# Two-layer graph and expert network: chosen expert's products four tiles ahead, aggregation fed tile by tile, last token sum from rows

**Trace summary.** The page is one execution under the profiler, slowest core; times in us unless marked ns, Lnnn a source line. Parts: engine busy times, 40 slices in busy tenths (PEclk is TensorE's granted clock), DMA queues, the critical chain, the costliest instruction groups (busy, mean ns, idle before and its releaser), DMA issues.

```text
span 616.4 us, 11871 instructions
## 1 busy us (share of the span) xinstructions
PE 516.9 (84%) x4561; PEld 368.0 (60%) x4562; DVE 460.5 (75%) x863; ACT 334.2 (54%) x644; POOL 70.1 (11%) x83
## 2 busy tenths in 40 slices
PE   2879999877577888888899857999799985999995
PEld 1846666554366777777777633544366654676762
DVE  6798887887599888888689855786555663687771
ACT  5364555455677888887666542343422127666550
POOL 3000000000000000000000110122233330042242
PEclk9799999999979999999999958999899978899999
DMA  7950000002001111110000029100001119455211
GB/s 202 358 186 2 1 2 1 2 4 86 3 1 44 45 45 44 45 44 2 2 1 2 1 86 349 61 1 0 3 11 44 54 67 367 181 204 199 86 49 46
DMA packets 25304, 45.11 MB, mean 73 GB/s; under 512 B 6961, under 2 KB 7205, under 8 KB 25248
## 3 DMA queue, kind: packets, MB, share of 16 engines
q1 hardware_dynamic: 23264, 39.16, 18.4%
q0 software_dynamic: 1952, 5.18, 2.3%
q10 hardware_dynamic: 32, 0.01, 0.0%
HBM read 33.23 MB, written 11.95 MB: 73 GB/s over the span
## 4 chain that ended last, share of the span: by engine, by line
PE 48%; DVE 24%; issue 13%; ACT 10%; POOL 3%; DMA 1%; ACTq 0%; POOLq 0%; DVEq 0%
PE bank L1295 7%; PE bank L1628 7%; PE bank L1616 6%; PE bank L1359 5%; DVE work L1008 5%; PE bank L1318 4%; ACT mid L621 4%; PE bank L1366 3%; PE bank L1538 2%; ACT mid L519 2%; PE bank L1473 2%; PE bank L1273 2%; DVE big L903 2%; PE bank L1460 2%; POOL row L463 2%
## 5 line engine op out<-in xcount | busy, mean ns | idle before, releaser
L1460 PE MATMUL bank<-big,work 128*128 128x130 f16 x1600 | 99.0, 223 | 26.1 <-DVE work L1008 15.3
L1460 PEld LDWEIGHTS bank<-big,work 128*128 128x128 f16 x1600 | 93.5, 99 | 31.4 <-DVE work L1008 12.8
L621 ACT ACTIVATE mid<-aux,small 128x1280 f16<-128x1280 f32 x72 | 94.0, 1353 | 22.4 <-DVE work L1008 21.6
L903 DVE TENSOR_TENSOR big<-mid 128x3072 f16<-128x3072 f16 (+3 forms) x52 | 88.3, 1743 | 8.4 <-PE bank L1366 8.4
L1359 PE MATMUL bank<-big 128*128 128x160 f16 x552 | 70.9, 241 | 13.6 <-ACT mid L519 4.4
L1008 DVE TENSOR_TENSOR work<-mid 128x1280 f16<-128x1280 f16 x72 | 58.1, 820 | 13.4 <-ACT mid L621 12.5
L1359 PEld LDWEIGHTS bank<-big 128*128 128x128 f16 x552 | 43.3, 103 | 34.7 <-issue 27.6
L1538 PE MATMUL bank<-mid 128*128 128x512 f16 x200 | 47.6, 389 | 3.3 <-POOL mid L437 3.3
L519 ACT ACTIVATE mid<-bank 128x160 f32 x92 | 28.0, 304 | 39.9 <-PE bank L1366 39.8
L1473 PE MATMUL bank<-big,mid 128*128 128x260 f16 x400 | 47.1, 275 | 0.1
L519 ACT ACTIVATE big<-bank 128x160 f32 x92 | 28.0, 304 | 30.4 <-PE bank L1366 28.0
(11 more groups left out here) (283 smaller groups left out, 957.9 us busy)
## 6 DMA issues: line engine op xcount, KB each, us to landing
big<-in_L_ffn_W SPq DMA_DIRECT2D x10, 1024.0 KB, 8.6
mid<-in_L_ffn_W SPq DMA_DIRECT2D x6, 1024.0 KB, 13.5
xperm_scratch<-work SPq DMA_DIRECT2D x1, 5753.0 KB, 20.1
aux<-thr_scratch SPq DMA_DIRECT2D x8, 640.0 KB, 3.8
aux<-xperm_scratch SPq DMA_DIRECT2D x8, 523.0 KB, 3.7
row<-in_x SPq DMA_DIRECT2D x1, 2304.0 KB
aux<-in_L_gnn_Ws SPq DMA_DIRECT2D x4, 256.0 KB, 4.5
work<-in_L_gnn_W SPq DMA_DIRECT2D x1, 1024.0 KB, 13.6
```

The lines of the kernel that those rows point to most:

```text
L621: act(zmask[i % 2], thr_bc[:, h % 2, :], ACT.Sigmoid, bias=steep[:, s, h:h + 1], scale=-STEEP).then_inc(sem("z_made"), 1)
L903: return V.tensor_tensor(out.rearrange("p c (v two) -> p c v two", two=2), values.rearrange("p (v two) -> p v two", two=2).unsqueeze(1).to ...
L1460: ins = mm(acc_region(h, t), cz[:, i % RZ, t * P:(t + 1) * P], VP[:, s, part, h, :, :].rearrange("p b f -> p (b f)"), start=False, stop=s ...
```

**Starting point.**

| what | value |
| --- | --- |
| median of 3 runs | 623.2 us (620.07 to 623.27) |
| the profiled execution's own time | 618.14 us |
| its span in the profile | 616.4 us |
| mean granted TensorE clock | 0.954 |
| TensorE busy | 516.9 us (84%) |
| VectorE busy | 460.5 us (75%) |
| ScalarE busy | 334.2 us (54%) |
| GpSimd busy | 70.1 us (11%) |
| chain that ended last, by engine | PE 48%, DVE 24%, issue 13%, ACT 10%, POOL 3% |

**Task.**

```python
x = x + gat(_layernorm(x), edge_index, ...)          # attention over the edges, 8 heads
# one expert of 16 for all tokens, chosen by the mean of the normed tokens
n = _layernorm(x)
scores = softmax(mean(n, axis=0) @ Wg + bg)
e = argmax(scores); gate = scores[e]
x = x + gate * (n @ We[e] + be[e])
# graph convolution with self loops
row = concat([src, arange(n)]); col = concat([dst, arange(n)])
dis = rsqrt(segment_sum(ones, row)); norm = dis[row] * dis[col]
h = _layernorm(x) @ W.T + b
x = x + relu(segment_sum(norm[:, None] * h[row], col))
x = x + routed_ffn(_layernorm(x), Wr, br, W1, b1, W2, b2)   # each token's best expert of 8
```

**Modification.**

- `ff` is issued four tiles ahead in place of two, into four PSUM banks (2, 3, 6, 7) in place of two. `ff(2)` and `ff(3)` come before the loop.
- The aggregation waits for all `ff` results to be read (`ff_used`), since it shares banks 6 and 7, and in its first output tile for each message tile's low half by itself, in place of all ten at once.
- The last tile's part of the token sum is formed by TensorE from the rows of x with the reciprocal deviation as the moving column, and from the negated mean times it; the last tile's transposes come after the gate's products.
- 24 zero products of 400 columns are put ahead of that sum (FILL_A), and FILL, ahead of the expert's first products, goes from 14 to 6.
- The router's weight sums (`Wr` with ones) move from before the expert's products to between their blocks. VectorE's and ScalarE's work on the last tiles' transposes moves behind the gate, and GpSimd's ten additions to the diagonal of C wait for the expert's index.

```diff
--- before.py
+++ after.py
@@ -44,7 +44,8 @@
 WS = 256.0
 RZ = 4
 WARM = 8
-FILL = 14
+FILL = 6
+FILL_A = 24
 FILL_G = 5
 BY_ACT = (0, 1, 2, 3, 4, 6, 7, 8, 9)
 AT_VALUE, AT_WEIGH, AT_NUMER, AT_LOW = 2, 4, 6, 7
@@ -291,6 +292,9 @@
 
             return (C, C2)[k % 2][:, :, bass.ds(at, WN)]
 
+        def ff_bank(t):
+            return bank[(2, 3, 6, 7)[t % 4]]
+
         def acc_region(h, t):
             return bank[4 * (h % 2) + t // 3][:, (t % 3) * 2 * FE:(t % 3 + 1) * 2 * FE]
 
@@ -427,6 +431,7 @@
 
             g.wait_ge(sem("U_done"), T)
             g.wait_ge(sem("deg_made"), T)
+            g.wait_ge(sem("gate_idx"), 1)
             for s in range(T):
                 d = C[:, s, s * P:(s + 1) * P]
                 last = nc.gpsimd.tensor_tensor(d, d, ident16[:, :], ALU.add)
@@ -644,9 +649,7 @@
                     degree(4 + t)
                 if t < T - 1:
                     token_sum(t)
-                else:
-                    a.wait_ge(sem("mean_ready"), 1)
-                ln_copy(T + t, bank[4 + t % 2], x2T[:, t, 0, :, :])
+                    ln_copy(T + t, bank[4 + t % 2], x2T[:, t, 0, :, :])
                 if t == T - 3:
                     a.wait_ge(sem("dis"), 1)
                     act(dis[:, :], deg[:, :], ACT.Sqrt).then_inc(sem("dis"), 1)
@@ -654,6 +657,7 @@
             a.wait_ge(sem("gate"), 2)
             act(gt[0:1, 1, :], gt[0:1, 0, :], ACT.Exp, bias=gs[0:1, 1:2], accum_out=gs[0:1, 2:3]).then_inc(sem("gate"), 1)
             act(gs[0:1, 7:8], ones[0:1, 0:1], ACT.Sqrt)
+            ln_copy(2 * T - 1, bank[4 + (T - 1) % 2], x2T[:, T - 1, 0, :, :])
 
             for k in range(K):
                 a.wait_ge(sem(f"ld_we{k}"), 16)
@@ -1040,7 +1044,7 @@
                 v.wait_ge(sem("x2_made"), t + 1)
                 ln_stats(T + t, xt)
                 ln_scale(T + t)
-                if t >= 1:
+                if 1 <= t < T - 1:
                     xT_low(T + t - 1, bank[4 + (t - 1) % 2], x2T[:, t - 1, :, :, :])
                 if t == T - 3:
                     v.wait_ge(sem("deg_made"), T)
@@ -1048,14 +1052,10 @@
                 if t == T - 1:
                     v.wait_ge(sem("dis"), 2)
                     V.reciprocal(dis[:, :], dis[:, :]).then_inc(sem("dis"), 1)
-            t = T - 1
-            v.wait_ge(sem("xt_psum"), T + t + 1)
-            V.tensor_reduce(msum[:, t, :], bank[4 + t % 2][:, :].rearrange("p (k m) -> p k m", k=K), AX.X, ALU.add).then_inc(sem("mean_ready"), 1)
-            v.wait_ge(sem("mean_ready"), 1)
             v.wait_ge(sem("xT_hi"), 2 * T - 1)
-            V.tensor_reduce(mean, msum.rearrange("p t k -> p k t"), AX.X, ALU.add).then_inc(sem("mean_ready"), 1)
-            v.wait_ge(sem("xT_hi"), 2 * T)
-            xT_low(T + t, bank[4 + t % 2], x2T[:, t, :, :, :])
+            link(V.tensor_reduce(mean, msum[:, 0:T - 1, :].rearrange("p t k -> p k t"), AX.X, ALU.add))
+            v.wait_ge(sem("last_sum"), 1)
+            V.tensor_tensor(mean, mean, bank[1][:, 0:K], ALU.add).then_inc(sem("mean_ready"), 1)
             v.wait_ge(sem("ld_w1"), 96)
             v.wait_ge(sem("gate"), 1)
             link(V.scalar_tensor_tensor(gt[0:1, 0, :], bank[2][0:1, 0:E0], 1.0 / NODES, bg[:, :], ALU.mult, ALU.add))
@@ -1064,11 +1064,12 @@
             link(V.scalar_tensor_tensor(gt[0:1, 2, :], gt[0:1, 0, :], gs[0:1, 0:1], iota16[0:1, :], ALU.is_ge, ALU.mult))
             link(V.tensor_reduce(gs[0:1, 3:4], gt[0:1, 2, :], AX.X, ALU.min))
             V.tensor_scalar(gidx[0:1, :], gs[0:1, 3:4], 99.0, None, ALU.add).then_inc(sem("gate_idx"), 1)
+            xT_low(2 * T - 2, bank[4 + (T - 2) % 2], x2T[:, T - 2, :, :, :])
             v.wait_ge(sem("gate"), 3)
             V.reciprocal(gs[0:1, 4:5], gs[0:1, 2:3]).then_inc(sem("gate"), 1)
             v.wait_ge(sem("gate"), 5)
-            V.tensor_copy(wr_sum[:, :], bank[7][:, E1:2 * E1])
             link(V.tensor_copy(gs[:, 5:6], bank[7][:, 0:1]))
+            xT_low(2 * T - 1, bank[4 + (T - 1) % 2], x2T[:, T - 1, :, :, :])
             v.wait_ge(sem("dis"), 3)
             for k in range(K):
                 v.wait_ge(sem("weight_hi"), 2 + K + k + 1)
@@ -1079,7 +1080,7 @@
             def x3(t):
                 v.wait_ge(sem("ff_done"), t + 1)
                 tmp = num[:, :, :].rearrange("p h f -> p (h f)")[:, 0:D]
-                V.scalar_tensor_tensor(tmp, bank[2 + t % 2][:, :], 1.0 / WS, be_bc[:, :], ALU.mult, ALU.add).then_inc(sem("ff_used"), 1)
+                V.scalar_tensor_tensor(tmp, ff_bank(t)[:, :], 1.0 / WS, be_bc[:, :], ALU.mult, ALU.add).then_inc(sem("ff_used"), 1)
                 v.wait_ge(sem("ff_used"), t + 1)
                 link(V.scalar_tensor_tensor(x[:, t, :], tmp, gs[:, 5:6], x[:, t, :], ALU.mult, ALU.add))
                 ln_stats(2 * T + t, x[:, t, :])
@@ -1095,6 +1096,8 @@
             for t in range(T + 2):
                 if t < T:
                     x3(t)
+                if t == 0:
+                    V.tensor_copy(wr_sum[:, :], bank[1][:, 64:64 + E1])
                 if 1 <= t <= T:
                     xT_low(2 * T + t - 1, bank[(t - 1) % 2], xTs[:, (t - 1) % 2, :, :, :])
                 if t < T:
@@ -1480,25 +1483,33 @@
             all_edges(1)
             pe.wait_ge(sem("raw_made"), 4 * H)
             for t in range(T):
-                tile_T(T + t, xh_ring[:, t % 2, :], bank[4 + t % 2])
+                if t < T - 1:
+                    tile_T(T + t, xh_ring[:, t % 2, :], bank[4 + t % 2])
                 if t + 2 < T:
                     all_edges(t + 2)
 
+            for _ in range(FILL_A):
+                mm(bank[6][:, 0:400], zero16[:, 0:P], zero16[:, :], start=True, stop=True)
             pe.wait_ge(sem("ld_w1"), 96)
-            pe.wait_ge(sem("mean_ready"), 2)
+            pe.wait_ge(sem("ln_rs"), 2 * T)
+            i = (T - 1) % 2
+            mm(bank[1][:, 0:K], ones[:, :], nm[:, i:i + 1].to_broadcast([P, K]), start=True, stop=False)
+            for k in range(K):
+                ins = mm(bank[1][:, k:k + 1], x[:, T - 1, k * P:(k + 1) * P], rs[:, i:i + 1], start=False, stop=k == K - 1)
+            ins.then_inc(sem("last_sum"), 1)
+            pe.wait_ge(sem("mean_ready"), 1)
             for k in range(K):
                 ins = mm(bank[2][0:1, 0:E0], mean[:, k:k + 1], Wg[:, k, :], start=k == 0, stop=k == K - 1)
             ins.then_inc(sem("gate"), 1)
             pe.wait_ge(sem("gate"), 4)
-            for k in range(K):
-                mm(bank[7][:, E1:2 * E1], ones[:, :], Wr[:, k, :], start=k == 0, stop=k == K - 1)
+            tile_T(2 * T - 1, xh_ring[:, (T - 1) % 2, :], bank[4 + (T - 1) % 2])
             mm(bank[7][:, 0:1], ones[0:1, :], gs[0:1, 4:5], start=True, stop=True).then_inc(sem("gate"), 1)
 
             def ff(t):
                 pe.wait_ge(sem("xT_ready"), T + t + 1)
-                if t >= 2:
-                    pe.wait_ge(sem("ff_used"), t - 1)
-                linear16(x2T[:, t, :, :, :], We, bank[2 + t % 2][:, :], "ff_done")
+                if t >= 4:
+                    pe.wait_ge(sem("ff_used"), t - 3)
+                linear16(x2T[:, t, :, :, :], We, ff_bank(t)[:, :], "ff_done")
 
             def lin_c(t):
                 pe.wait_ge(sem("xT_ready"), 2 * T + t + 1)
@@ -1510,6 +1521,9 @@
                 mm(bank[6][:, 0:400], zero16[:, 0:P], zero16[:, :], start=True, stop=True)
             pe.wait_ge(sem("xT_ready"), T + 2)
             for k in range(K):
+                if k == 2:
+                    for j in range(K):
+                        mm(bank[1][:, 64:64 + E1], ones[:, :], Wr[:, j, :], start=j == 0, stop=j == K - 1)
                 pe.wait_ge(sem("weight_hi"), 2 + K + k + 1)
                 for t in range(2):
                     for xp in range(2):
@@ -1519,21 +1533,25 @@
                     ins = mm(bank[2 + t][:, :], x2T[:, t, 0, k, :], We[:, 1, k, :], start=False, stop=k == K - 1)
                     if k == K - 1:
                         ins.then_inc(sem("ff_done"), 1)
+            ff(2)
+            ff(3)
             for t in range(T + 1):
                 if t < T:
                     tile_T(2 * T + t, xh_ring[:, t % 2, :], bank[t % 2])
                 if t >= 1:
                     lin_c(t - 1)
-                if t + 2 < T:
-                    ff(t + 2)
+                if t + 4 < T:
+                    ff(t + 4)
 
             pe.wait_ge(sem("loops"), 1)
-            pe.wait_ge(sem("h_lo"), T)
+            pe.wait_ge(sem("ff_used"), T)
 
             def agg(t, half):
                 if t >= 2 and half == 0:
                     pe.wait_ge(sem("relu_made"), t - 1)
                 for s in range(half * T // 2, (half + 1) * T // 2):
+                    if t == 0:
+                        pe.wait_ge(sem("h_lo"), s + 1)
                     for part in range(2):
                         ins = mm(bank[6 + t % 2][:, :], C[:, s, t * P:(t + 1) * P], hp[:, s, part, :],
                                  start=s == 0 and part == 0, stop=s == T - 1 and part == 1)
```

**Effect.** Change in run time: -1.5%.

The changed kernel took 612.47 us, median of 4 runs (612.24 to 612.79), against 622.35 us of the kernel before (620.07 to 623.27). The ratio is 0.9847 with a 95% interval from 0.9817 to 0.9877, a gain of 9.5 us (7.7 to 11.4).

The account below looks back on a forecast made before the run. It saw the kernel waiting in a relay: last norm, gate, weight load, first products, a TensorE-filled loop, a tail. Front, loop and aggregation start sum to 10 to 11 us, less one for the clock: 613.2 us, range 608.5 to 618.5.

Parts of the forecast that it names:

- the front of the layer: From the last tile's norm through the gate to the expert's first products: 4 to 4.7 us saved in all.
- the clock: TensorE's granted clock in the thinner tail of the loop: lower, so one microsecond is taken off the summed gain.
- the later stages: Everything behind the start of the aggregation: should shift whole, with none of the gain given back.
- the loop's term: Last loop iterations run at VectorE's pace, each losing its 1.01 us of waiting: about 3 us over three.
- The start of the aggregation: Aggregation starts right behind the last graph products, at 432.8 us and not at 436.03: 3.3 us.
- forming the last tile's sum from the rows: Ahead of the gate, the row sum skips ScalarE's norm, the transpose and the reduction: index 1.8 us earlier.
- GpSimd's additions leaving VectorE's way: Ahead of the gate, GpSimd's additions no longer hinder VectorE: 0.4 us more for the index.
- The step that failed: Expert's first products: with fewer zero products and router sums before them, the weights set the pace; about 2.5 us more.
- The forecast's strongest danger: Clock stays at 0.50 from the gate: 24 first products cost 5.2 us more, aggregation's first 40 nearly 7; ends at 624.7 us.

**Why the prediction was right, and which steps were not.**

It gave 613.2 us with a range from 608.5 to 618.5, and 612.47 us was measured. Three of its terms were sized wrongly: the front of the layer, given 4 to 4.7 us, brought 1.4 us in the trace; the clock, given a loss of 1 us, brought a gain, 1.7 us in the aggregation and 1.6 us within the loop's term; and the later stages, taken to shift whole, gave back 1.6 us. The errors nearly cancel, so it is partly luck that the total came so close. Its sum, 10 to 11 us less 1, makes 9 to 10 us; it took the upper end.

**The main cause.** TensorE's two long waits around the layer's loop are gone, 4.0 us for the first tile's norm and 3.3 us ahead of the aggregation, and so is the half clock behind each. In exchange it waits 0.8, 1.5 and 1.3 us in the last iterations. With the expert's products issued four tiles ahead and the aggregation fed tile by tile, and nothing else changed, the kernel took 615.79 us, a gain of 7.3 us (4.6 to 10.0) of the 9.5. In the traces the time from the end of the first two tiles' products with the expert to the aggregation falls from 61.8 to 55.2 us, and the aggregation's first 40 products from 10.48 to 8.80 us. With only the front of the layer changed the kernel took 618.85 us, a gain of 3.0 us (1.9 to 4.2).

**The loop: 3 us forecast, 3.1 us measured, by another sum.** The forecast was that two more tiles' products fill TensorE's wait for the first tile's norm, and that the last iterations, which have no such product left, then run at VectorE's pace and lose 1.01 us of waiting each, 3 us over three. The last iterations did gain: from the seventh tile's transposes to the last tile's TensorE needed 13.2 us instead of 15.8, 2.6 us less, but unevenly, 1.7, 0.9 and under 0.1 us. The step that the forecast left out lies at the loop's start. The two tiles' products are 5.2 us of work and the wait was 4.0 us, so filling it would by itself have cost 1.1 us. Instead the kernel was 0.5 us ahead at the seventh tile, since the kernel before had run at half clock behind this wait. In its timeline the transposes and products there take 4.7 us from start to start (a tile's transposes, 12 products, the next transposes):

```profile
378.31 1.12 PE L1273 MATMUL bank<-ident,xh_ring 128*128 128x128 f32 x4 [4.03 <-ACT xh_ring L505]
379.22 3.96 PE L1295 MATMUL bank<-mid,aux 128*128 128x512 f16 x12
383.01 0.60 PE L1273 MATMUL bank<-ident,xh_ring 128*128 128x128 f32 x4
```

In the changed kernel the same amount of work takes 3.1 us, 1.6 us less:

```profile
381.95 0.66 PE L1276 MATMUL bank<-ident,xh_ring 128*128 128x128 f32 x4
382.44 2.75 PE L1298 MATMUL bank<-mid,xT_ring 128*128 128x512 f16 x12
385.03 2.75 PE L1298 MATMUL bank<-mid,aux 128*128 128x512 f16 x12
```

So about half of the loop's 3.1 us is regained clock. That it counts in full is seen in the kernel with only the front changed, which has the same wait of 4.03 us: there this piece took 5.5 us, 0.8 us more than in the kernel before, and the aggregation began later by the same 0.8 us, counted from the end of the first products. VectorE's wait of 1.01 us per iteration was slack of an engine that followed TensorE; it turns into gain only in iterations where TensorE has run out of work.

**The start of the aggregation: as forecast.** The forecast was 3.3 us from starting it behind the last graph product. Measured were 3.5 us: with only the wait for all ten low halves put back, the stretch took 58.6 us instead of 55.2.

**The clock: feared as a loss, measured as a gain.** The prediction took one microsecond off for a lower clock in the thinner end of the loop. The granted clock stayed at 1.00 there, with waits of 0.77, 1.51 and 1.27 us between TensorE's pieces of work. The kernel before had two falls instead. The one behind the 4.03 us wait is in the loop's sum above; the windows of that kernel show it (length, busy of PE, PEld, DVE, ACT, POOL, granted clock, DMA):

```profile
378.00:383.00 5.00, 4.69 (x16) 2.40 (x17) 2.71 (x8) 1.77 (x4) 0.00 (x0) 0.66 1.05 400
```

The other was behind the 3.29 us wait ahead of the aggregation: there the clock went to half for some three microseconds, which cost 1.7 us. The wait and the cost went together: with the wait put back alone, the 40 products took 10.48 us again. The row for these products already showed it and was used only as a danger: they took 262 ns each, where ten of the same form right behind them took 216 ns each. The Trainium skill, TensorE: Matmul & The Clock Gate, section What's actually happening, says that "the default state is throttled, and activity releases the throttle"; the windows here agree, half clock behind waits and full clock in steady work.

**The front: 4 to 4.7 us forecast, 1.4 in the changed kernel's trace.** The index of the chosen expert came early as forecast: 1.9 us from forming the last tile's sum from the rows (forecast 1.8) and 0.45 us from GpSimd's additions leaving VectorE's way (forecast 0.4). The step that failed is the next one, that with fewer zero products and router sums ahead of them the expert's weight blocks would set the pace of the first products and give 2.5 us more. In the changed kernel's trace 0.9 us of the 2.3 were lost again, since TensorE idled 1.9 us behind the scores and its clock fell to 0.50 from 363 to 369.8 us, just for the expert's first products. With zero products across that gap and 14 instead of 6 behind it, the clock stayed at 1.00 and the products ended 15.7 us after the last tile's statistics, against 17.6 in the changed kernel and 18.5 before. So even at full clock the front gives 3.3 us with the 0.45, not 4 to 4.7: the two tiles' 24 products and the router sums are 6.1 us of TensorE's own work behind the first block. Where the clock rises differs from execution to execution; four traces with this same front had the products end 16.2 to 17.6 us after the statistics, two with the old front 18.5 and 19.5. The 3.0 us timed for the front alone (618.85 us) fit this spread; the changed kernel's trace is the least favourable of the four.

**"Later stages should shift whole" failed by 1.6 us.** VectorE's split of the last layer's first weights, 4.5 us, was in nobody's way while TensorE was late: in the three kernels where the aggregation waits for all low halves, the stretch from the end of its first 40 products to GpSimd's addition for the third tile took 6.4 us. Now it stood ahead of the first tile's statistics and beside GpSimd's addition, which took 2.33 us instead of 1.09. With the split moved behind the routing loop that stretch took 6.4 us again instead of 8.0, and the kernel 609.2 us (ratio to the kernel before 0.9817, 0.9785 to 0.9848). The Trainium skill, SBUF — State Buffer, section SBUF: two separate sides, describes a port pair that VectorE and GpSimd hold one at a time, for a VectorE instruction with two SBUF inputs against a GpSimd one that reads SBUF; the two durations agree with it, and so do VectorE's sums in the kernel before, 0.94 us for the last tile beside GpSimd's additions and 0.70 us for the ninth without.

**The last scatter, which the forecast didn't touch.** Far behind the change, GpSimd's instruction for the last scatter of rows took 0.99 us in the profile of the kernel before and 3.08 us in that of the changed kernel, and the rows landed 2.1 us later. In the six traces with 3.07 or 3.08 us, VectorE's split of the next weights had started 0.06 or 0.07 us earlier; in the two with 0.99 us it started 0.18 us later. The kernel with the first split moved is one of the two, so part of its gain can be this and not the 1.6 us. How often either order comes in the timed executions isn't known, since only one of each kernel is traced.

**The forecast's strongest danger didn't come.** It was that half clock would hold through the expert's first products and the aggregation's and end at 624.7 us. Half clock on the first products was real, but cost 1.9 us in the trace and not 5.2, and it didn't reach the aggregation.

**The zero products ahead of the sum earn nothing measurable.** Without them the index came 1.04 us later and the kernel took 611.86 us, ratio 0.9852 (0.9822 to 0.9882) against 0.9847 with them. The expert's first products ended only 0.16 us later than with them, as their half clock ended earlier.

Left open: the medians of the changed kernel and of the one with zero products across the gate, 611.85 us, can't be told apart, so that the 1.85 us are shown in traces alone. The segments of the two traces add up to 8.1 us where the medians differ by 9.5. The profiled execution of the kernel before was 4 us faster than its median; 2.1 us of that would be the scatter's fast landing if its other executions had the slow one, and the rest wasn't traced.

**What to carry to other kernels.**

TensorE's waits of 3.3 and 4.0 us in this kernel had two prices each, the wait and the half clock behind it, 1.6 to 2.4 us; look for the second in the mean duration of the products that follow a wait. Before moving work into a wait, compare the two: 5.2 us of products into 4.0 us of wait were 1.1 us too many, made good here by the 1.6 us of clock that came back. Work on another engine that was hidden behind a late stage comes into the open when that stage starts earlier, so list what the other engines do in the microseconds that the gain vacates. Zero products ahead of a gap held no clock behind it here: see first whether a later gap lets the clock fall before the work that matters.

**What the runs showed of the hardware.**

- In the changed kernel the granted clock fell to 0.50 at 363 us, behind small products and an idle time of 1.9 us, and with that time filled by zero products, and 14 in place of 6 behind it, it stayed at 1.00. Waits of up to 1.5 us at the end of the loop, with longer work between them, left it at 1.00.
- Behind TensorE's wait of 4.03 us for the first norm, the same transposes and 12 products took 4.7 us in the kernel before and 5.5 us in the one with only the front changed, against 3.1 us at full clock in the changed kernel.
- The last scatter landed after 3.08 or 3.09 us in two profiled executions and after 5.17 or 5.18 us in six. GpSimd's issuing instruction took 0.99 us in the two, where it started 0.18 us ahead of a VectorE instruction of 2.3 us with both inputs in SBUF, and 3.07 or 3.08 us in the six, where it started 0.06 or 0.07 us behind it.
